# Merging equal target rows tile by tile along a chain, instead of inside groups of four tiles

## The edit

Rows are merged inside a tile and with the next tile only, and the sums are handed on as a chain: `same` holds for each tile one block against itself and one against the next tile (8 blocks of 128 columns for a group, 10 before). The product of a tile adds, through the block of the tile before, that tile's finished sums. ScalarE writes each tile's sums to SBUF by itself, times `last`, which is 1 in the last of the equal rows of a tile and 0 elsewhere. A row is scattered if nothing equal comes later in its tile or in the next. Two scatters at a time may be under way: one waits for the landing of the scatter two tiles back, on one of two semaphores. Gathers are issued between single scatters. In the second relational pass the messages stay float32, and ScalarE copies them out instead of VectorE. ScalarE's code in the edge passes is unrolled. TensorE puts the merging of a tile of the group before behind every two relations; in the message pass out products come two groups behind.

```diff
-SAME_COLS = GT * (GT + 1) // 2 * P
-def same_block(same, s, start, stop):
-    at = s * (s + 1) // 2 * P
-    return same[:, at + start * P:at + stop * P]
+SAME_COLS = 2 * GT * P
+LINE_COLS = GE + P
+def own_block(same, t):
+    return same[:, 2 * t * P:(2 * t + 1) * P]
+def next_block(same, t):
+    return same[:, (2 * t + 1) * P:(2 * t + 2) * P]
+def is_last_tile(g, t):
+    return isinstance(g, int) and g == GROUPS_E - 1 and t == GT - 1
+def line_cols(g, t):
+    return P if is_last_tile(g, t) else 2 * P
+def line_load(sp, dst_row, dst_line, g):
+    cols = GE if is_last_tile(g, GT - 1) else LINE_COLS
+    return sp.dma_start(dst_row[:, 0:cols], dst_line[bass.ds(g * GE, cols)].partition_broadcast(P))
+def tiles_landed(g, t):
+    return 16 * (2 * g + t // 2)
...
-    PARTS = 1 if norm else 3
-    KIND = F32 if norm else BF16
-    msg = sb(f"{name}_msg", [P, 2, PARTS, GE], KIND)
-    same = sb(f"{name}_same", [P, 2, SAME_COLS], KIND)
-    summed = sb(f"{name}_summed", [P, 2, GE])
+    msg = sb(f"{name}_msg", [P, 2, GE])
+    same = sb(f"{name}_same", [P, 2, SAME_COLS])
+    summed = sb(f"{name}_summed", [P, UNROLL, GE])
...
-            def scatter(g):
-
-                pool.wait_ge(summed_ready, g + 1)
-                if norm:
+            def scatter(g, t):
+
+                pool.wait_ge(summed_ready, GT * g + t + 1)
+                if norm and t == 0:
                     pool.wait_ge(scat_step, 3 * g + 3)
-                wait(pool, added, 64 * g)
-                for t in range(GT):
-                    k = g * GT + t
-                    pool.indirect_dma_start(
-                        s, bass.IndirectOffsetOnAxis(ap=c["scat"][:, k:k + 1], axis=0),
-                        summed[:, g % 2, t * D:(t + 1) * D], None,
-                        bounds_check=NODES - 1, oob_is_err=False, compute_op=ALU.add).then_inc(added, 16)
+
+                wait(pool, added[t % 2], tiles_landed(g, t))
+                k = g * GT + t
+                pool.indirect_dma_start(
+                    s, bass.IndirectOffsetOnAxis(ap=c["scat"][:, k:k + 1], axis=0),
+                    summed[:, g % UNROLL, t * D:(t + 1) * D], None,
+                    bounds_check=NODES - 1, oob_is_err=False, compute_op=ALU.add).then_inc(added[t % 2], 16)
 
             if not norm:
                 gathers.issue(pool, x, gathers.issued + FIRST_GATHERS)
-            done = gathers.issued
-            for g in range(GROUPS_E):
-                gathers.issue(pool, x, TILES_E - (TILES_E - done) * max(0, GATHER_STEPS - 1 - g) // GATHER_STEPS)
-                scatter(g)
-
-            pool.wait_ge(added, 64 * GROUPS_E)
+            done, steps = gathers.issued, GT * GATHER_STEPS
+            for k in range(TILES_E):
+                gathers.issue(pool, x, TILES_E - (TILES_E - done) * max(0, steps - 1 - k) // steps)
+                scatter(k // GT, k % GT)
+
+            for k in range(2):
+                pool.wait_ge(added[k], tiles_landed(GROUPS_E, 0))
...
-            def count_earlier(i, u, t):
+            def count_later(i, u, t):
 
                 g = UNROLL * i + u
                 if t == 0:
 
                     dve.wait_ge(rows_in[u], 32 * (i + 1))
                     wait(dve, scat_step, 3 * g)
-                to = (t + 1) * P
+                cols = line_cols(g, t)
                 ins = nc.vector.scalar_tensor_tensor(
-                    out=same_block(before, t, 0, t + 1), in0=dst_row[:, u, 0:to], scalar=c["dstf"][:, bass.ds(g * GT + t, 1)],
-                    in1=c["earlier"][:, GE - to:GE], op0=ALU.is_equal, op1=ALU.mult, accum_out=count[:, t:t + 1])
+                    out=found[:, t, 0:cols], in0=dst_row[:, u, t * P:t * P + cols],
+                    scalar=c["dstf"][:, bass.ds(g * GT + t, 1)], in1=c["later"][:, 0:cols],
+                    op0=ALU.is_equal, op1=ALU.mult, accum_out=count[:, t:t + 1])
                 if t == GT - 1:
                     ins.then_inc(scat_step, 1)
...
+                nc.vector.tensor_scalar(c["last"][:, bass.ds(g * GT, GT)], count[:], IN_TILE, None, ALU.is_lt)
...
-            def message_parts(i, u):
-
-                g = UNROLL * i + u
-                bank, parts = ps[:, 2 + u % 2, :], msg[:, u % 2, :, :]
-
-                dve.wait_ge(product, g + 1)
-                wait(dve, pair_product, g - 1)
-                nc.vector.tensor_scalar(parts[:, 0, :], bank, 0.0, None, ALU.add).then_inc(msg_step, 1)
...
-                dve.wait_ge(msg_step, 4 * g + 3)
-                nc.vector.tensor_tensor(parts[:, 2, :], rest[:], parts[:, 1, :], ALU.subtract).then_inc(msg_step, 1)
...
-                nc.scalar.copy(msg[:, u % 2, 0, :], ps[:, 2 + u % 2, :]).then_inc(msg_step, 1)
-
-            def sums(i, u):
-                g = UNROLL * i + u
-
-                act.wait_ge(pair_product, g + 1)
-                wait(act, added, 64 * (g - 1))
-                nc.scalar.copy(summed[:, u % 2, :], ps[:, 4 + u % 2, :]).then_inc(summed_ready, 1)
+                wait(act, pair_product, GT * (g - 1))
+                nc.scalar.copy(msg[:, u % 2, :], ps[:, 2 + u % 2, :]).then_inc(msg_step, 1)
+
+            def sum_tile(i, u, t):
+
+                g = UNROLL * i + u
+
+                act.wait_ge(pair_product, GT * g + t + 1)
+                if norm and t == 0:
+                    act.wait_ge(scat_step, 3 * g + 3)
+                if g >= UNROLL:
+                    act.wait_ge(added[t % 2], tiles_landed(g - UNROLL, t) + 16)
+                nc.scalar.activation(summed[:, u, t * D:(t + 1) * D], ps[:, 4 + u % 2, t * D:(t + 1) * D],
+                                     ACT.Identity, scale=c["last"][:, g * GT + t:g * GT + t + 1]).then_inc(
+                                         summed_ready, 1)
...
-                l, m, n = ahead(i, u, -2), ahead(i, u, 1), ahead(i, u, 2)
+                k, l, m, n = ahead(i, u, -2), ahead(i, u, -1), ahead(i, u, 1), ahead(i, u, 2)
+                if k:
+                    sum_tile(*k, 3)
+                if l:
+                    messages(*l)
                 if m:
                     turned_rows(*m)
-                if l:
-                    sums(*l)
-                equalities(i, u)
                 if n and norm:
                     ln.deviations(nc, act, c["eps"], n[1], UNROLL * n[0] + n[1])
                     normalise(*n)
                 elif n:
                     fetched(*n)
-                if norm:
-                    messages(i, u)
-
-            sweep(act, step)
-            for g in (GROUPS_E - 2, GROUPS_E - 1):
-                sums(g // UNROLL, g % UNROLL)
+                if l:
+                    sum_tile(*l, 0)
+                differences(i, u)
+                if l:
+                    sum_tile(*l, 1)
+                equalities(i, u)
+                if l:
+                    sum_tile(*l, 2)
+
+            unrolled(step)
+            before, end = GROUPS_E - 2, GROUPS_E - 1
+            sum_tile(before // UNROLL, before % UNROLL, 3)
+            messages(end // UNROLL, end % UNROLL)
+            for t in range(GT):
+                sum_tile(end // UNROLL, end % UNROLL, t)
...
-            def multiply(i, u):
-                g = UNROLL * i + u
-
-                wait(pe, msg_step, MSG_STEPS * (g - 1))
-                for r in range(NREL):
+            def multiply(i, u, relations):
+                g = UNROLL * i + u
+                if relations[0] == 0:
+
+                    wait(pe, msg_step, g - 1)
+                for r in relations:
 
                     pe.wait_ge(mask_ready, NREL * g + r + 1)
                     for t in range(GT):
@@ -1315,21 +1342,27 @@
                                                masked[:, u % 2, r, t * P:(t + 1) * P], w[:, r, :],
                                                start=(r == 0 and t == 0), stop=(r == NREL - 1),
                                                skip_group_check=True)
-                ins.then_inc(product, 1)
-
-            def add_pairs(i, u):
-                g = UNROLL * i + u
-
-                pe.wait_ge(msg_step, MSG_STEPS * (g + 1))
-                pe.wait_ge(same_step, 2 * g + 2)
-                wait(pe, summed_ready, g - 1)
-                for t in range(GT):
-                    for s in range(t, GT):
-                        for p in range(PARTS):
-                            ins = nc.tensor.matmul(ps[:, 4 + u % 2, t * D:(t + 1) * D],
-                                                   same_block(same[:, u % 2, :], s, t, t + 1),
-                                                   msg[:, u % 2, p, s * D:(s + 1) * D],
-                                                   start=(s == t and p == 0), stop=(s == GT - 1 and p == PARTS - 1))
+                if relations[-1] == NREL - 1:
+                    ins.then_inc(product, 1)
+
+            def add_pairs(i, u, t):
+
+                g = UNROLL * i + u
+                first_tile = isinstance(g, int) and g == 0 and t == 0
+                out = ps[:, 4 + u % 2, t * D:(t + 1) * D]
+                if t == 0:
+
```

(177 more changed lines are left out.)

71 lines of the change are left out of this document (30 added, 41 removed).

## What the kernel has to compute

```python
def _rgcn_layer(x, W, SW, b, src, dst, rel):          # twice; W is [8, 128, 128]
    xt = jnp.einsum('nd,rde->rne', x, W)
    agg = jax.ops.segment_sum(xt[rel, src], dst, num_segments=x.shape[0])
    return jax.nn.relu(agg + x @ SW + b)

# message layer
edge_input = jnp.concatenate([x[senders], x[receivers], edge_attr], axis=-1)
msg = layer_norm(jax.nn.relu(jax.nn.relu(edge_input @ eW1 + eb1) @ eW2 + eb2), eg, ebeta)
node_agg = jax.ops.segment_sum(msg, receivers, num_segments=x.shape[0])
upd = jax.nn.relu(jnp.concatenate([x, node_agg], axis=-1) @ nW1 + nb1) @ nW2 + nb2
return layer_norm(x + upd, ng, nbeta)

# around them
h = jnp.maximum(_layernorm(x), 0.0);  x = x + _L0_gnn_ref(h, ...)
h = jnp.maximum(_layernorm(x), 0.0);  x = x + _L1_gnn_ref(h, ...)
```

## The kernel as it stood

| | before |
|---|---|
| median of three runs | 2694.54 us |
| profiled execution, its span | 2687.72 us, 2686.0 us |
| TensorE, VectorE, ScalarE, GpSimd busy | 2132.3, 2026.0, 1542.4, 1773.4 us |
| 392 scatters of the relational passes, busy on GpSimd | 632.4 us, 1613 ns each |
| 196 scatters of the message pass, busy on GpSimd | 328.6 us, 1676 ns each |
| 6272 records of relation products, TensorE | 720.5 us |
| 2450 records of merging products in the relational passes, TensorE | 207.4 us |

### Profiler output for the unedited kernel

How to read it: one execution, slowest core, us unless ns; L and a number is a source line. 1 busy time by engine, 2 the same in 40 slices (tenths; PEclk the granted TensorE clock), 3 DMA queues, 4 the chain that set the end, 5 groups by cost and what they waited for, 6 DMA issues and landing times. The chain is left out here.

```text
span 2686.0 us, 54255 instructions
## 1 busy us (share of the span) xinstructions
PE 2132.3 (79%) x16219; PEld 1866.3 (69%) x16219; DVE 2026.0 (75%) x6853; ACT 1542.4 (57%) x3284; POOL 1773.4 (66%) x1381
## 2 busy tenths in 40 slices
PE   5778999999588899999981665578887676639997
PEld 5777999999587899989881655545554444427775
DVE  7888888888333687777753888689997776738999
ACT  7996666666243344454443788645554344417887
POOL 7773777777577478877766777578888878850000
PEclk9999999999799899999995888889998888879999
DMA  8993455455299634444435999877887776739998
GB/s 280 316 321 126 99 104 107 104 107 118 40 360 364 207 72 72 83 79 84 78 50 179 409 417 417 331 243 224 222 229 203 194 202 175 194 69 364 409 407 339
DMA packets 296033, 564.05 MB, mean 210 GB/s; under 512 B 88628, under 2 KB 145377, under 8 KB 295905
## 3 DMA queue, kind: packets, MB, share of 16 engines
q1 hardware_dynamic: 186144, 484.03, 50.7%
q0 software_dynamic: 109760, 78.51, 17.9%
HBM read 368.35 MB, written 205.52 MB: 214 GB/s over the span
## 5 line engine op out<-in xcount | busy, mean ns | idle before, releaser
L1082 POOL DMA_INDIRECT s<-E_summed,c_scat x392 | 632.4, 1613 | 242.1 <-issue 98.5
L1314 PE MATMUL ps<-c_w,E_masked 128*128 128x128 f32 x6272 | 720.5, 276 | 3.0 <-DVE E_masked L1117 2.8
L1314 PEld LDWEIGHTS ps<-c_w,E_masked 128*128 128x128 f32 x6272 | 712.0, 193 | 3.8 <-DVE E_masked L1117 3.8
L1117 DVE SCALAR_TENSOR_TENSOR E_masked<-E_type_row,E_hT 128x512 f32<-128x512 int32 x784 | 484.3, 690 | 63.4 <-ACT E_hT L1234 50.8
L372 POOL DMA_INDIRECT gathered<-s,c_src x392 | 417.6, 1065 | 165.6 <-issue 117.6
L1463 POOL DMA_INDIRECT s<-E_summed,c_scat x196 | 328.6, 1676 | 74.5 <-issue 59.6
L372 POOL DMA_INDIRECT gathered<-in_x,c_src x196 | 189.5, 967 | 70.7 <-issue 59.1
L591 PE MATMUL ps<-c_sl,N_hT 128*128 128x128 f32 x1568 | 200.2, 283 | 17.6 <-DVE N_out L413 15.4
L1329 PE MATMUL ps<-E_msg,E_same 128*128 128x128 bf16 (+1 forms) x2450 | 207.4, 242 | 1.0 <-DVE E_msg L1167 1.0
L591 PEld LDWEIGHTS ps<-c_sl,N_hT 128*128 128x128 f32 x1568 | 188.1, 197 | 26.4 <-ACT N_hT L538 18.6
L1451 POOL DMA_INDIRECT gathered<-h,c_near x164 | 170.4, 1039 | 50.0 <-issue 45.4
(11 more groups left out here) (136 smaller groups left out, 4328.5 us busy)
## 6 DMA issues: line engine op xcount, KB each, us to landing
s<-N_out SPq DMA_DIRECT2D x147, 512.0 KB, 5.9
N_xin<-in_x SPq DMA_DIRECT2D x98, 512.0 KB, 10.0
N_sin<-s SPq DMA_DIRECT2D x98, 512.0 KB, 6.7
E_dst_row<-in_dst_line SPq DMA_DIRECT2D x147, 256.0 KB, 4.6
E_type_row<-in_type SPq DMA_DIRECT2D x98, 256.0 KB, 3.6
N_xin<-s SPq DMA_DIRECT2D x49, 512.0 KB, 6.4
h<-N_h SPq DMA_DIRECT2D x49, 512.0 KB, 7.8
E_base<-s SPq DMA_DIRECT2D x49, 512.0 KB
```

The costliest lines, as they stand in the source:

```text
L1082: pool.indirect_dma_start(s, bass.IndirectOffsetOnAxis(ap=c["scat"][:, k:k + 1], axis=0), summed[:, g % 2, t * D:(t + 1) * D], None, bound ...
L1117: nc.vector.scalar_tensor_tensor(out=masked[:, u % 2, r, :], in0=type_row[:, u, :], scalar=float(r), in1=hT[:, u % 2, :], op0=ALU.is_equal ...
L1314: ins = nc.tensor.matmul(ps[:, 2 + u % 2, t * D:(t + 1) * D], masked[:, u % 2, r, t * P:(t + 1) * P], w[:, r, :], start=(r == 0 and t == 0 ...
```

## Timing with the edit

Run time went up by 3.8%.

The changed kernel takes 2801.74 us (median of four runs, 2799.21 to 2809.08) against 2695.44 us: 1.0376 times as long, 95% interval 1.0304 to 1.0449. It became slower; 2647 us, and at most 2688 us, had been forecast.

What follows compares the result with a forecast made beforehand. TensorE was taken to bound the first relational pass, GpSimd's issues the second and the message pass. Gains of 15 + 30 + 3 = 48 us gave 2647 us, between 2605 and 2688.

Steps and rivals of the forecast that it cites:

- 2.50 us for a landing: First relational pass, tail: four scatters need 2 x (1.54 + 2.50) = 8.1 us instead of 9.6, saving about 12 us.
- Records on TensorE: First relational pass: 84 records per group instead of 88, 9.35 us, 20 us less over 49 groups, mostly lost to stalls.
- Second relational pass: GpSimd's issues bound this pass and gathers already hide the landing, so only about 30 us can be won.
- the issues themselves set a floor: Second relational pass: GpSimd has 55 issues in 100 us, 81.6 us busy plus 0.30 us behind each, so 98%.
- Message pass: GpSimd has 60 issues in 100 us; their number stays, so only about 3 us are won.
- The rival that was named: Both relational passes: chain product, ScalarE, product stalls TensorE 1 us per group, giving 2745 us; slower had chance 0.07.
- five of the seven stages untouched: Whole kernel: five of seven stages stay unchanged; the change acts in the three edge passes.

## Looking back

### Why the prediction was wrong

**The main cause.** The kernel got slower because at most two scatters may be under way, and a scatter's landing (from the end of its issue on GpSimd to the release of what waits for it) takes 4 to 5 us where a group's loads run beside it. With the limit raised from two to four, and nothing else changed, the kernel took 2641.47 us instead of 2801.74: some 160 us, more than the 106 us that the change had cost. Against the kernel before, timed beside each, that is a ratio of 0.9753 instead of 1.0376. The waits of ScalarE for landed scatters in the relational passes fell from 252.3 to 18.4 us. Long landings hurt under the old rule too, by which the four scatters of a group wait for all four of the group before: put back on the new chain, with the gathers in bursts, it took 2755.05 us, as loads then often fell beside the one landing that it waits for.

**The step that failed: 2.50 us for a landing.** The prediction let four scatters, each waiting for the one two tiles back, need 2 x (1.54 + 2.50) = 8.1 us, less than the 9.6 us of the old rule. The 2.50 us came from the end of the first pass, where the loads are over, and from the one landing in four that the old rule waits for. In the changed kernel the first pass shows 4.84 us (median of 41 waits with loads issued around the landing) and 2.55 us (24 without). With 4.84 us the sum is 2 x (1.54 + 4.84) = 12.8 us for four tiles; the pass ran at about 11.5 us a group (first scatters of groups 7 and 35: 327 and 650 us), as not every landing is long. The old rule with the same landing needs 4 x 1.85 - 0.30 + 4.84 = 11.9 us, and with 2.50 us 9.6 us: it pays for one landing in four tiles, the new one for two. By this sum the new rule wins while a landing is below 4 us or so (7.1 + L = 3.1 + 2L), and loses above.

**Why the old profile hid it.** In the old kernel the loads of a group went out between its scatters (in the first pass at 444.68 us, with scatters issued from 443.68 to 450.97), and the last landing, the only one waited for, fell behind them: 2.5 us in the median over that pass. In the message pass a landing could take as long as four gathers with their gaps, which went out meanwhile, and no wait appeared: issue ended at 2055.23 us, the next scatter started at 2061.03, 5.8 us later.

**Records on TensorE: right.** 84 records a group at 111 ns, 9.35 us, was the forecast for the first relational pass. With four scatters in flight TensorE was busy throughout a stretch of 200 us with 1795 records, 111 ns each, and groups followed each other by 9.3 to 9.4 us. In the changed kernel this was covered by the landings: the pass took 541.4 us, not about 465.

**Second relational pass: wrong.** It was argued that the landing is hidden behind gathers already, so that only a gain was left, some 30 us. It lost 23 us. There are 66 gathers for the first 168 tiles, so two of three gaps between scatters hold none. Of 47 waits above 0.5 us (tiles 8 to 167 of the changed kernel), 25 came with no gather between a scatter and the one two tiles back; in the other 22 one gather stood there, and the release still came 4.1 us (median) after the end of the issue. With the gathers in bursts, two in flight, the pass took 507.7 us, near the 504.5 us before the change, so the placing of gathers may have a part in this pass. That the issues themselves set a floor was right: with four in flight GpSimd had 111 issues in 200 us, 166.5 us busy and 0.30 us behind each, full, and the pass took 473.2 us.

**Message pass: wrong.** The number of issues stayed, as said, but the pass lost 32 us instead of winning 3. Only about half of that is waiting: the idle time before scatters rose from 74.5 to 89.9 us. One gather between scatters (about 1.2 us and a gap) doesn't always cover the landing: where scatters waited, the release came 5.1 us (median of 22) after the end of the issue two tiles back. The other part was a term that the prediction held fixed, what an issue costs: 164 gathers took 1164 ns each between single scatters, against 1039 ns in bursts before (190.8 against 170.4 us), while the scatters took 9 us less. With four in flight the gathers stayed at 1172 ns, and the pass at 621.5 us, 4 us above the 617.1 us before the change. With gathers in bursts and two in flight they took 1062 ns. Why a gather between scatters takes longer to issue stays open.

**The rival that was named: wrong.** Slower was put down to stalls in the chain product, ScalarE, product. With four in flight the chain ran as it is, and TensorE had no gap in 200 us of either relational pass. In 49 of the 62 waits above 0.3 us in which TensorE waited for a tile's sum in the relational passes of the changed kernel, ScalarE was itself waiting, or had waited within the 1.5 us before, for a landing that frees a slot of `summed`, the buffer of sums to be scattered. (The prediction also calls five of the seven stages untouched; it is four, and no term of its sum used that.)

**Gathers in between: not the cause of the loss as a whole.** With them again in bursts and two scatters in flight the kernel took 2822.65 us, and the message pass 697.2 instead of 649.1 us: there gathers in between help, as they fill part of a landing. The relational passes got 12 and 20 us shorter in bursts, and why isn't shown.

**How the loads get into it.** Without the 256 KB of type loads for each group, still with two in flight, the first pass went from 541.4 to 505.3 us. With the old rule put back on the new chain, the next group's first scatter in the relational passes came 3.97 to 5.30 us after the last issue of a group in the 31 cases where a type load was issued in the last 1.3 us before that end, and 3.63 us at most in the other 65. The Trainium skill, page "DMA: Bandwidth & Descriptors", section "Queues, rings and completion order", says that a DMA engine takes turns between the queues it has work for, a packet at a time. By that rule a scatter lands later beside a load, and the trace agrees with 4.84 against 2.55 us; no run here separates taking turns from other ways of sharing the engines.

### What to carry to other kernels

Before a wait is narrowed to fewer transfers in flight, read the landing in the busy middle of the stage, for every position of the transfers and not only where the old kernel happens to wait, and compare it with the depth, the number of transfers that may be under way: depth x (issue + gap) should exceed issue + longest landing. If rows are already merged so that no two scatters hit one row, order needs no tight wait, and a deeper window cost only semaphores here. And where a wait names a compute engine, see how far that engine is ahead: it may be waiting for the same transfer.

### What was not expected of the hardware

The landing of a scatter depends on what else the DMA engines carry at that moment, by 2.55 to 4.84 us in one pass (medians), with SyncE's loads on another queue. The same program on GpSimd had a median distance of 2.93 us or 4.18 us, in the second relational pass, from the last issue of a group to the next group, after the loads had moved in phase. Little of it shows in the busy time of a scatter on GpSimd, 1613 ns in the mean before the change and 1679 ns after it, in the relational passes: the Trainium skill, page "Perfetto Trace Analysis", section "DMA Instruction — SWDGE (GPSIMD)", says that the end which the profile shows for such an instruction is that of writing descriptors, not of moving data, and the traces agree, as successors that had to wait were released 2.2 us or more after that end.
